# One-hots built per unit, inputs loaded in another order, and a first bias added by VectorE in a four-layer graph network

### What does this kernel compute?

```
all_msgs = einsum('nh,thd->ntd', x, message_W) + message_b   # 8 types
messages = segment_sum(all_msgs[src, edge_type], dst)        # layer 0, then a GRU cell
hr = einsum('nd,rdo->rno', x, weight)
out = relu(segment_sum(hr[edge_type, src], dst) + x @ self_loop_weight + bias)   # layer 2
```

### What does the change do?

x is loaded first on SyncE's queue; the last, short row of each edge list and the last x tile go to GpSimd's queue. The transposes alternate between two PSUM regions. VectorE, behind its index work, moves the first typed products out and adds a bias broadcast to 128 partitions in float32; the split and the bias product go. The flag product for unsorted edges is done ahead of the typed products. Every one-hot is a `tensor_scalar` of one unit, where a `tensor_tensor` with broadcast inputs wrote 6, 4 or 8 units.

```
 
         @block.sync
         def _(sp):
+            sp.dma_start(xn[:, 0:FULL * P].rearrange("p (t d) -> p t d", d=FEAT),
+                         x[0:FULL * P, :].rearrange("(t p) d -> p t d", p=P)).then_inc(loaded_x, 16)
             sp.wait_ge(e_padded, 1)
             cut = (ROWS - 1) * PER
             for tile, arr, skip in ((l_dst, dst, 0), (l_next, dst, 1), (l_code, src, 0), (l_type, etype, 0)):
                 sp.dma_start(tile[0:ROWS - 1, :], arr[skip:skip + cut].rearrange("(p t) -> p t", t=PER)).then_inc(loaded_e, 16)
-                sp.dma_start(tile[ROWS - 1:ROWS, 0:LASTP - skip], arr[cut + skip:EDGES].rearrange("(a t) -> a t", a=1)).then_inc(loaded_e, 16)
-            sp.wait_ge(x_padded, 1)
-            sp.dma_start(xn[:, 0:FULL * P].rearrange("p (t d) -> p t d", d=FEAT),
-                         x[0:FULL * P, :].rearrange("(t p) d -> p t d", p=P)).then_inc(loaded_x, 16)
-            sp.dma_start(xn[0:LASTN, FULL * P:PADN], x[FULL * P:NODES, :]).then_inc(loaded_x, 16)
 
             def typed(k):
 
...
             pool.memset(l_code, 0)
             pool.memset(l_type, 0).then_inc(e_padded, 1)
             pool.memset(xn[:, FULL * P:PADN], 0.0).then_inc(x_padded, 1)
+            pool.wait_ge(e_padded, 1)
+            cut = (ROWS - 1) * PER
+            for tile, arr, skip in ((l_dst, dst, 0), (l_next, dst, 1), (l_code, src, 0), (l_type, etype, 0)):
+                pool.dma_start(tile[ROWS - 1:ROWS, 0:LASTP - skip], arr[cut + skip:EDGES].rearrange("(a t) -> a t", a=1)).then_inc(loaded_tails, 16)
+            pool.wait_ge(x_padded, 1)
+            pool.dma_start(xn[0:LASTN, FULL * P:PADN], x[FULL * P:NODES, :]).then_inc(loaded_tails, 16)
             link(pool.memset(identf[:, :], 0.0))
             link(pool.affine_select(out=identf[:, :], in_=identf[:, :], compare_op=ALU.not_equal, fill=1.0,
                                     base=0, pattern=[[-1, P]], channel_multiplier=1))
...
         def _(act):
 
             act.dma_start(L0W_sb[:, :, :], L0W.rearrange("t h d -> h t d")).then_inc(loaded_l0, 16)
-            act.dma_start(L0b_raw[:, 0, :], L0b.rearrange("t d -> (t d)").partition_broadcast(96)).then_inc(loaded_l0, 16)
+            act.dma_start(L0b_bc, L0b.rearrange("t d -> (t d)").partition_broadcast(P)).then_inc(loaded_l0, 16)
             for n, w in ((W1i, W1), (W2i, W2), (C1L, c1l), (C1R, c1r), (C2L, c2l), (C2R, c2r), (L3i, L3W)):
                 act.dma_start(wraw[:, n, :], w).then_inc(loaded_w, 16)
             for n, w in ((IH, w_ih), (HH, w_hh)):
...
             act.dma_start(L3b_bc[:, :], L3b.partition_broadcast(P)).then_inc(loaded_w, 16)
             act.dma_start(L2W_sb[:, :, :], L2W.rearrange("t h d -> h t d")).then_inc(loaded_w, 16)
 
-            with act.Fori(0, GROUPS) as i:
+            for i in range(GROUPS):
                 act.wait_ge(x_turned, i + 1)
-                act.activation(xT[:, ds(i * GW, GW)], region(1), ACT.Copy).then_inc(xT_ready, 1)
+                act.activation(xT[:, i * GW:(i + 1) * GW], region(1 + i % 2), ACT.Copy).then_inc(xT_ready, 1)
+
+            act.wait_ge(weights_turned, 1)
+            act.activation(wT[:, :, :].rearrange("p k d -> p (k d)"), PS[:, 0:12 * FEAT], ACT.Copy).then_inc(weights_ready, 1)
+            act.activation(w3a[:, :], bank(4, FEAT + 2 * HEADS), ACT.Copy).then_inc(weights_ready, 1)
+
+            act.wait_ge(picked, 1)
+            act.activation(code_cols[:, :], bank(0, TU), ACT.Copy).then_inc(code_kept, 1)
+            act.activation(lo4.rearrange("p (a u) -> p a u", a=2), PSB[:, 4:6, 0:WUP // 2], ACT.Copy).then_inc(low_kept, 1)
+            act.wait_ge(rows_picked, 1)
+            act.activation(unit_src[:, :, :].rearrange("p a u -> p (a u)"), bank(1, HALVES * PAIR_UNITS), ACT.Copy).then_inc(src_kept, 1)
 
             def typed(k):
                 def unit(i, j, half, first):
...
                     for j in range(GROUP):
                         for half in range(2):
                             unit(i, j, half, False)
-
-            typed(0)
-            act.wait_ge(weights_turned, 1)
-            act.activation(wT[:, :, :].rearrange("p k d -> p (k d)"), PS[:, 0:12 * FEAT], ACT.Copy).then_inc(weights_ready, 1)
-            act.activation(w3a[:, :], bank(4, FEAT + 2 * HEADS), ACT.Copy).then_inc(weights_ready, 1)
-
-            act.wait_ge(picked, 1)
-            act.activation(code_cols[:, :], bank(0, TU), ACT.Copy).then_inc(code_kept, 1)
-            act.activation(lo4.rearrange("p (a u) -> p a u", a=2), PSB[:, 4:6, 0:WUP // 2], ACT.Copy).then_inc(low_kept, 1)
-            act.wait_ge(rows_picked, 1)
-            act.activation(unit_src[:, :, :].rearrange("p a u -> p (a u)"), bank(1, HALVES * PAIR_UNITS), ACT.Copy).then_inc(src_kept, 1)
 
             def keep_window(w, b, i, tail):
                 if b % 4 == 0:
...
                 return xn[:, ds(i * GW + j * P, P)]
 
             pe.wait_ge(const_ready, 1)
-            pe.wait_ge(loaded_x, 32)
+            pe.wait_ge(loaded_x, 16)
+            pe.wait_ge(loaded_tails, 16 * 5)
             for i in range(GROUPS):
-                turn_group(1, node_tile, i).then_inc(x_turned, 1)
-                pe.wait_ge(xT_ready, i + 1)
+                if i > 1:
+                    pe.wait_ge(xT_ready, i - 1)
+                turn_group(1 + i % 2, node_tile, i).then_inc(x_turned, 1)
+            pe.wait_ge(bad_ready, 1)
+            pe.matmul(bank(6, 1), onesf[0:ROWS, :], bad[0:ROWS, 0:1], start=True, stop=True).then_inc(bad_sum, 1)
 
             def typed(k, w):
 
...
                     if not (first and u < 5):
 
                         pe.wait_ge(typed_evac[k], i * (2 * GROUP) + u - 4)
-                    last = pe.matmul(bank(u % 5), xT[:, ds(i * GW + j * P, P)],
-                                     w[:, 4 * half:4 * half + 4, :].rearrange("p t d -> p (t d)"), start=True, stop=(k == 1))
-                    if k == 0:
-
-                        last = pe.matmul(bank(u % 5), onesb[:, :], L0b_parts[:, 512 * half:512 * half + 512], start=False, stop=True)
-                    last.then_inc(typed_done[k], 1)
+                    pe.matmul(bank(u % 5), xT[:, ds(i * GW + j * P, P)],
+                              w[:, 4 * half:4 * half + 4, :].rearrange("p t d -> p (t d)"), start=True, stop=True).then_inc(typed_done[k], 1)
                 for i in range(GROUPS):
                     for j in range(GROUP):
                         for half in range(2):
                             unit(i, j, half, i == 0)
-                    if k == 0 and i == 0:
-                        pe.wait_ge(bad_ready, 1)
-                        pe.matmul(bank(5, 1), onesf[0:ROWS, :], bad[0:ROWS, 0:1], start=True, stop=True).then_inc(bad_sum, 1)
 
             pe.wait_ge(xT_ready, GROUPS)
             pe.wait_ge(loaded_l0, 32)
-            pe.wait_ge(bias_split, 1)
             typed(0, L0W_sb)
 
             pe.wait_ge(loaded_w, 16 * 27)
...
                 dve.wait_ge(dve_seq, steps[0])
 
             dve.memset(att[:, :], 0.0).then_inc(att_zeroed, 1)
-            link(dve.memset(L0b_parts[:, :], 0.0))
-            dve.wait_ge(loaded_l0, 32)
-
-            for p0 in (0, 32, 64):
-                here = slice(p0, p0 + 1)
-                raw, rest = L0b_raw[here, 0, :], L0b_raw[here, 1, :]
-                for _ in range(p0 // 32):
-                    link(dve.tensor_copy(L0b_parts[here, :], raw))
-                    link(dve.tensor_tensor(rest, raw, L0b_parts[here, :], ALU.subtract))
-                    raw, rest = rest, raw
-                ins = dve.tensor_copy(L0b_parts[here, :], raw)
-                if p0 < 64:
-                    link(ins)
-            ins.then_inc(bias_split, 1)
-            dve.wait_ge(loaded_e, 16 * 8)
+            dve.wait_ge(loaded_e, 16 * 4)
+            dve.wait_ge(loaded_tails, 16 * 5)
             dve.wait_ge(const_ready, 1)
 
             link(dve.tensor_tensor(f_val, l_dst, l_next, ALU.is_gt))
...
             link(dve.tensor_single_scalar(l_type, i_tmp, 7, ALU.arith_shift_right))
             dve.tensor_copy(f_hi, l_type).then_inc(picks_ready, 1)
 
+            dve.wait_ge(loaded_l0, 32)
+            for n in range(10 * GROUPS):
+                i, u = divmod(n, 2 * GROUP)
+                j, half = divmod(u, 2)
+                dve.wait_ge(typed_done[0], n + 1)
+                if i > 0 and half == 0:
+                    dve.wait_ge(typed_written[j], 16 * i)
+                dve.tensor_tensor(typed_out[:, j, 512 * half:512 * half + 512], bank(u % 5), L0b_bc[:, 512 * half:512 * half + 512], ALU.add)\
+                    .then_inc(typed_evac[0], 1)
 
             dve.wait_ge(loaded_w, 16 * 27)
             link(dve.tensor_tensor(bcol[:, B_R:B_R + 1], bcol[:, B_IH:B_IH + 1], bcol[:, B_HH:B_HH + 1], ALU.add))
...
             dve.wait_ge(src_kept, 1)
             dve.memset(PS[:, :], 0.0).then_inc(banks_zero, 1)
 
-            def per_unit(tile, at, n, width):
-                return tile[:, at:at + n].unsqueeze(2).broadcast_to([P, n, width])
-
```

(27 more changed lines are left out.)

### Where does the old version spend its time?

How to read it: one execution, slowest core, us unless ns; L and a number is a source line. 1 busy time by engine, 2 the same in 40 slices (tenths; PEclk the granted TensorE clock), 3 DMA queues, 4 the chain that set the end, 5 groups by cost and what they waited for, 6 DMA issues and landing times.

```text
span 2954.6 us, 44540 instructions
## 1 busy us (share of the span) xinstructions
PE 2242.1 (76%) x8520; PEld 1231.2 (42%) x8607; DVE 1419.4 (48%) x5430; ACT 764.1 (26%) x2166; POOL 1712.8 (58%) x2532
## 2 busy tenths in 40 slices
PE   1967667666678989975555555559999999999994
PEld 0433333333444444433333333335555555555552
DVE  1265555555263333301111110247777777777777
ACT  1423333333242323320000000013333333333332
POOL 1067767676600000047777777438888888888882
PEclk9976655676588999975555555555555555555555
DMA  2412222222212223141111111111111111111111
GB/s 66 178 48 85 82 78 80 80 82 79 84 76 93 99 106 148 70 162 48 49 48 48 48 48 48 29 44 35 36 34 35 34 34 35 34 35 35 34 34 29
DMA packets 73263, 188.94 MB, mean 64 GB/s; under 512 B 25562, under 2 KB 35912, under 8 KB 71620
## 3 DMA queue, kind: packets, MB, share of 16 engines
q0 software_dynamic: 43008, 90.54, 11.2%
q1 hardware_dynamic: 16900, 73.78, 6.5%
q10 hardware_dynamic: 13248, 23.31, 2.1%
HBM read 137.08 MB, written 50.45 MB: 63 GB/s over the span
## 4 chain that ended last, share of the span: by engine, by line
PE 30%; POOL 21%; issue 20%; DMA 11%; SPq 6%; DVE 6%; ACT 4%; POOLq 1%; ACTq 1%; DVEq 0%
DMA big<-typed_table,code_cols 10%; PE PS L927 9%; POOL big L516 7%; SPq L353 5%; POOL big L476 4%; POOL big L507 4%; PE PS L831 4%; PE PS L839 4%; PE PS L761 3%; ACT big L592 2%; DVE big L1231 2%; PE PS L738 2%; POOL big L494 1%; POOL big L498 1%; PE PS L1001 1%
## 5 line engine op out<-in xcount | busy, mean ns | idle before, releaser
L476 POOL DMA_INDIRECT big<-typed_table,code_cols x880 | 929.0, 1056 | 945.0 <-DMA typed_table<-work 485.1
L839 PE MATMUL PS<-big 128*128 128x128 f32 x1760 | 551.2, 451 | 288.9 <-DMA big<-typed_table,code_cols 254.5
L839 PEld LDWEIGHTS PS<-big 128*128 128x128 f32 x1760 | 397.0, 300 | 451.6 <-issue 448.5
L516 POOL DMA_INDIRECT big<-gat_table,big x464 | 447.8, 965 | 185.0 <-issue 80.4
L1236 DVE TENSOR_TENSOR big<-count_f,rel 128x512 f32<-128x512 f32 (+1 forms) x165 | 142.0, 861 | 588.6 <-PE PS L839 588.6
L1480 DVE TENSOR_REDUCE big<-PS 128x4 f32<-128x1024 f32 x232 | 284.1, 1225 | 201.2 <-PE PS L1015 201.2
L831 PE MATMUL PS<-big 128*128 128x416 bf16 x611 | 236.3, 495 | 169.5 <-SPq L355 84.5
L1015 PE MATMUL PS<-big,headsel 12*128 12x128 bf16 x1856 | 279.7, 303 | 32.4 <-issue 30.6
L1001 PE MATMUL PS<-big 128*128 128x132 f32 x928 | 284.0, 461 | 6.4 <-issue 1.6
L1015 PEld LDWEIGHTS PS<-big,headsel 12*128 12x128 bf16 x1856 | 157.1, 125 | 246.5 <-issue 246.5
L1013 PE MATMUL PS<-ident,big 128*128 128x512 bf16 x377 | 232.3, 616 | 0.8 <-ACT big L717 0.8
(11 more groups left out here) (242 smaller groups left out, 2722.8 us busy)
## 6 DMA issues: line engine op xcount, KB each, us to landing
big<-counts SPq DMA_DIRECT2D x12, 3328.0 KB, 10.4
typed_table<-work SPq DMA_DIRECT2D x50, 512.0 KB, 2.6
counts<-big ACTq DMA_DIRECT2D x49, 416.0 KB
big<-typed_table,code_cols POOLq DMA_INDIRECT x880, 2.5
big<-gat_table,big POOLq DMA_INDIRECT x464, 2.5
gat_table<-rows SPq DMA_DIRECT2D x1, 1725.0 KB, 10.7
out_dram<-rows SPq DMA_DIRECT2D x4, 320.0 KB
big<-counts SPq DMA_DIRECT2D x2, 416.0 KB, 3.0
```

What stands on the lines that cost most here:

```text
L476: pool.indirect_dma_start(g[:, u % SG, :], None, typed_table, bass.IndirectOffsetOnAxis(ap=code_cols[:, u:u + 1], axis=0)).then_inc(arrive ...
L516: pool.indirect_dma_start(gg[:, u.slot, half, :], None, gat_table, bass.IndirectOffsetOnAxis(ap=ix[:, u.slot, half:half + 1], axis=0))\
L839: pe.matmul(PS[:, ds(tile * P, P)], g[:, b, :], one[:, u % SR, :], start=False, stop=True, skip_group_check=True).then_inc(sum_done[k], 1)
```

### How long did it take before?

| stage (us from the span's start) | what ends it |
|---|---|
| 0 to 51.5 | x and the edges have landed |
| 51.5 to 69.0 | x transposed, five groups of about 3.5 us |
| 69.0 to 126.5 | 50 typed products, one per 1.08 us once running: 0.86 us on the chain for the float32 product and 0.22 for the bias |
| 130 to 176 | picks and row numbers |
| 183 to 804 | first gather stage, with counting |
| 1240 to 1289 | typed products of layer 2, last table write |
| from 1289 | second gather stage |

### Did it help?

Run time went up by 1.6%.

The changed kernel takes 3005.58 us (median of four runs, 2996.89 to 3008.87), the kernel before 2958.54 us beside it: ratio 1.0157, 95% interval 1.0119 to 1.0195. It is slower by 1.6%, with an interval clear of 1. The profiled execution has a span of 2995.1 us, 40.5 us more than before.

What follows compares the result with a forecast made beforehand. Three limits: TensorE waiting for x at the start, for SyncE's releases and VectorE's one-hots in the first gather stage, and GpSimd's gathers in the second. Gains 27 + 10 + 40 = 77 us, so 2877 us, range 2835 to 2925.

Steps and rivals of the forecast that it cites:

- three stages: The change was taken to act on the start and both gather stages, each with another limit, for 77 us in sum.
- The start: Before the gathers: x and edges landed by about 24 us, typed products leaving from about 55 to 99; gain about 27 us.
- The first gather stage: TensorE waits there for SyncE's releases and VectorE's one-hots; one-hots written unit by unit free products sooner, 10 us.
- The second gather stage: Bound by GpSimd: gathers beside two-input one-hots take 1.86 us, not 0.94; short one-input instructions win 40 us of 51.
- The way to the slower side that was named: Short instructions hold GpSimd out too: 0.2 us more on each of 880 gathers, about 3100 us; chance of slower 0.04.

### Why was the prediction wrong?

The prediction summed three gains (27 us at the start, 10 in the first gather stage, 40 in the second) to 2877 us. Measured were 3005.58 us against 2958.54 us of the kernel before, 1.6% slower.

**The main cause lies outside the sum: VectorE's attention loop was moved to a place in its program where its code is fetched again in every turn.** The step that failed is the one that let the change act on three stages alone. It put the attention (layer 3) at nothing because that layer does not use the touched functions, and the attention took 96.2 us more, 1029.3 us from its first to its last gather instead of 933.1. The prediction costed what the instructions do and not where the added ones put the code behind them. The change adds about 1600 VectorE instructions ahead of an untouched loop of 273. In the changed kernel VectorE then waits 98.6 us in 27 pieces of up to 3.9 us at the jump back, and the instruction queue moves 96 packets between 2200 and 2900 us where the kernel before had none. With 40 one-column memsets that run while VectorE waits for its first loads and only move the loop, the changed kernel took 2909.46 us against 2964.17 us of the kernel before (ratio 0.9818); with 98 of them, the kernel before took 3055.93 us (1.0311). With 128 the changed kernel stayed at 2993.50 us, in one run. The Trainium skill, "Runtime: NRT & Kernel Launch", section "Instruction fetch mechanics", says that a taken branch whose target is not among the blocks on hand stalls for a fetch, and the 3.69 us stop at the jump agrees. It gives blocks of 256 instructions; by that, moving the loop by 128 instructions should have changed its place, and it did not, so here the measurement decides: the effect repeats after 128, and blocks of 256 do not explain it.

With the loop moved to a fast place, the change is worth 54.7 us (2964.17 less 2909.46), not the 77 of the sum. Most of what is missing lies in the first two terms.

**The start: right in direction, mis-sized.** The prediction let x and the edges land by 24 us, the first typed products leave at about 55 and the start win 27 us; the first gather won 11.0. TensorE did begin at 14.04 us, and VectorE moved the 50 typed products out from 73.1 to 115.5 us, 42 us where 44 were forecast. But the last edge load, now issued behind x, left at 22.55 us, the edges reached VectorE at 49.65 us (45.80 before), and VectorE's index work, 23 us long, stands ahead of the first products, which so left 18 us later than forecast. The step that failed is the landing time of the edges. That it is x, brought forward, that delays them is not shown: no run put x back alone.

**The first gather stage: no gain.** The prediction counted 10 us for one-hots that come out one by one. From the first gather of that stage to the copy of its sums (808.5 us before, 795.9 after) it took 659.1 us before and 657.5 after. VectorE's busy time from 150 to 800 us rose from 342.32 to 456.70 us: a 16-column one-hot has a mean of 257 ns by itself, where one instruction for six had 253, and the 128- and 400-column ones add to it. TensorE's wait for VectorE at the counting product rose from 19.8 to 66.8 us. Other waits there shrank by about as much: the wait for SyncE's releases from 81.5 to 61.4 us, and the idle time that nothing in the profile ends from 36.5 to 10.9. With the counting one-hots in batches again, and the attention loop at a fast place, the kernel took 2908.86 us against 2909.46 with all one-hots by unit.

**The second gather stage: right.** The prediction counted 40 us because the two-input one-hot held GpSimd's gather back, 1.86 us instead of 0.94. The stage, from the last table write to the last gather, shrank by 45.1 us, from 600.8 to 555.7. With one two-input instruction for eight units put back in that stage alone, and the attention loop at a fast place, it took 592.8 us, and the kernel 2949.81 us, 40.4 more than the 2909.46 with unit one-hots. Before, the 54 gathers of the stage beside a one-hot took 1.86 us on average; after, the 105 beside unit one-hots took 0.98. The Trainium skill, "SBUF — State Buffer", section "Who interferes with whom", states that a VectorE instruction with two SBUF inputs contends with a GpSimd instruction that reads SBUF; the gather, which takes its row numbers from SBUF, agrees with it.

**The way to the slower side that was named did not happen.** It let the short instructions hold GpSimd out, one behind the other. The gathers' mean fell from 1056 to 955 ns, and a gather beside eight unit one-hots took 0.99 us.

What stays open: how many blocks of code the chip keeps for an engine, and why a turn brings about five packets when 273 instructions lie in three or four blocks of 128. Counted in the built programs, the loop began at 56 modulo 128 where it was slow and at 86 and 96 where it was fast; no other place was tried, so blocks smaller than 128 are not ruled out. Why the issue of an edge load takes up to 9.93 us was not tried either. Nor was a short two-input or a long one-input one-hot, so whether the number of inputs or the length of the instruction frees the gather is not shown by a run.

### What carries over to other kernels?

Unrolling an early stage moves all code behind it on that engine; where a loop of some hundred instructions follows, look at its jump back for waits that nothing in the profile ends and in its stretch for packets on the instruction queue, and try a few idle instructions ahead of it (40 here) before the change is judged. Beside GpSimd gathers that set the pace, many short one-input VectorE instructions can be worth more than fewer long two-input ones, here some 40 us, even though VectorE is busier for it. When a load is brought forward on a queue, follow the last of those behind it: here TensorE began to transpose x 37 us earlier and VectorE got its edges 4 us later.

### What did the runs show of the hardware?

The place of one loop in an engine's program was worth 96 us of 2955, 3.3 us in each of its turns, with no change in any instruction of it. The packets on the instruction queue that came with it have 8.1 KB each, some two together and some alone. A one-hot of 16 columns and one of 128 columns take VectorE nearly the same mean time in the profile, 257 and 254 ns. The single gather of about 14 us at the start of the first gather stage comes with the batched, two-input counting one-hots (14.24 us before, 15.27 us with them put back, 1.20 us without) and does not show in the total.
